# A three-layer graph network on one core: attention summed over an edge list instead of over dense 1250 x 1250 strips

## The diff under test

The first layer still counts edges densely, in the same windows, but the counts are not stored to memory any more. Inside its first part `front` now also makes **edge lists**. The edges are sorted by destination tile, each tile's list is padded to whole pairs of 128-edge chunks, and 88 pairs (176 chunks of 128 slots) are the fixed total. For each of the 160 columns of 125 edges DVE writes a one-hot of the slot's place in its chunk (`lo`, 8 columns in one instruction) and two one-hots of the chunk scaled by source and key (`hi`, 320 instructions), and PE multiplies them into two [128 x 176] tables, in 20 parts of 8 matmuls between the transforms. W is first copied from one place in memory to another before it is loaded, and x turned (`xT`) and other tiles share space. The sums of W2 with q2 and k2 move from the first part to the windows of tiles 1 to 9. ACT and POOL split the normed x into high and low parts (`xH`, `xL`) at the end of the stage.

`attention_heads` and `second_layer` are replaced by one function, `relation_layer`, which is called twice (fl_ with four heads, sl_ with one):

- It transforms x in 60 units of 18 float32r matmuls for all heads at once. ACT copies each result, adds a column of ones (for the sum of weights) and the k logit, and SP stores the unit to `d_xr`, one row of 776 or 772 float32 per relation and node.
- The maxima are made through the mask as before: 120 in fl, 30 in sl.
- Each destination's q logit minus its maximum is brought to the slots by small matmuls (`pick`, 22 pieces of 8 chunks) with a one-hot of the destination row that is loaded as a broadcast (`d_dl`). In fl these run among the pairs, in sl in the transforms.
- POOL gathers, for each of the 176 chunks, 128 rows of `d_xr` with an indirect transfer into a ring of 16 chunks that overlays `xH` and `xL`. DVE forms the logits of a quad of four chunks (`alpha`) and ACT takes the exponential. DVE makes weighted one-hots [128 x 125], for each head and chunk, and PE multiplies them with the gathered rows, two chunks into one pair of PSUM banks. DVE adds each pair to the accumulator of its tile at an address read from the pair table.

The core of the diff (`front`'s list part, then the new function's sum over pairs):

```diff
+            sp.dma_start(d_w0, w0).then_inc(w0_copied, 16)
...
+            sp.wait_ge(w0_copied, 16)
...
-                    for r in range(R):
-                        us = slice(r * NT, (r + 1) * NT)
-                        sp.dma_start(d_C[us, :, g * CG:(g + 1) * CG].rearrange("u p n -> p u n"), C[:, g % 2, us])\
-                          .then_inc(counts_out[g % 2], 16)
...
+            def list_hots(b):
+                if b >= LR:
+                    v.wait_ge(list_used, b - LR + 1)
+                i_c = io[0:P, 0:CH].rearrange("p (o n) -> p o n", o=1).to_broadcast([P, LB, CH])
+                k = lo[:, b * LB:(b + 1) * LB].rearrange("p (t o) -> p t o", o=1).to_broadcast([P, LB, CH])
+                v.tensor_tensor(lo_hot[:, b % LR], i_c, k, ALU.is_equal).then_inc(lo_made, 1)
+                for c in range(b * LB, (b + 1) * LB):
+                    for a, val in enumerate((idf[:, 0], key)):
+                        v.tensor_scalar(hi_val[:, c % (LR * LB), a], io[0:P], hi[:, c:c + 1], val[:, c:c + 1], ALU.is_equal, ALU.mult)\
+                         .then_inc(hi_made, 1)
...
+            for i in range(XR):
+                pool.wait_ge(xs_out[i], 32 * len([k for k in range(NU) if k % XR == i]))
+            pool.wait_ge(xr_done, NU)
+            for c in range(NCH):
+                if c >= 4 * QR and c % 2 == 0:
+                    pool.wait_ge(pair_done, (c - 4 * QR) // 2 + 1)
+                pool.indirect_dma_start(rows(c // 4)[:, c % 4], None, d_xr,
+                                        bass.IndirectOffsetOnAxis(ap=edge_row[:, c:c + 1], axis=0)).then_inc(gathered[c // 4 % QR], 16)
...
+            for q in range(NQ + 2):
+                if q < NQ:
+                    g = piece_before(q)
+                    if g is not None:
+                        hot_rows(g)
+                    alpha(q)
+                if 1 <= q <= NQ:
+                    weighted_hot(q - 1)
+                    if first and q < NQ:
+                        plain_hot(q)
+                if q >= 2:
+                    p = 2 * (q - 2)
+                    if p % 8 == 0:
+                        ts = kit.tiles_of(pair_tile, p, 8, DVE)
+                    for i in range(2):
+                        add_pair(p + i, ts[(p + i) % 8])
+                if q < NQ and q % 2 and piece_before(q - 1) is not None:
+                    take_picked(piece_before(q - 1))
...
+                for c in (2 * p, 2 * p + 1):
+                    r = rows(q)[:, c % 4]
+                    for a in range(2):
+                        o = ps[0:P, 2 * (p % PR) + a]
+                        if first:
+                            for s in range(HH):
+                                mm = pe.matmul(o[:, s * (W + 2):(s + 1) * (W + 2)], hot[:, q % 2, c % 4, a * HH + s],
+                                               r[:, a * SW + s * (W + 2):a * SW + (s + 1) * (W + 2)], start=(c % 2 == 0 and s == 0),
+                                               stop=(c % 2 == 1), skip_group_check=True)
```

More of the change, by code:

```diff
@@ L46 @@
 GROUPS = [(0, 500), (500, 500), (1000, 250)]
-HALF = N // 2
-HT = HALF // P
-ZC = FH + 2
+NPAIR = (E + NT * (2 * CH - 1)) // (2 * CH)
+NCH = 2 * NPAIR
+NQ = NCH // 4
+QR = 4
+PIECE = 8
+PW = PIECE * CH
+NPIECE = NCH // PIECE
+WHY = "a pair's tile is counted from the ends of nine tiles where the table is made"
 class Kit:
@@ L251, in _ @@
             sp.dma_start(spans[:], d_span.rearrange("(o m) t -> o m t", o=1).to_broadcast([NW, 2, NG])).then_inc(span_in, 16)
[L252 to L257, removed]
+            for u in range(RG):
+                load(NT + u)
             sp.wait_ge(bounds_made, 1)
@@ L290, in _ @@
                 sp.wait_ge(s_out[i], 32 * UNITS // 2)
[L291 removed]
+            sp.wait_ge(dst_out, 16)
             for i in range(GR):
@@ L1596, in _ @@
-            for t in range(HT, NT):
-                take(t)
-                variance(t)
-                if t > HT:
-                    scale_and_shift(t - 1)
-            scale_and_shift(NT - 1)
+            if first:
+                for q in range(U):
+                    for h in range(H):
+                        masked_max(q, h)
+                make_rows()
+            else:
+                for c in range(FC):
+                    weight_low(0, c)
+                for k, (b, j) in enumerate(units):
+                    if j >= NT - FC and b + 1 < NB:
+                        weight_low(b + 1, j - (NT - FC))
+                    if FIRST_MAX <= k < FIRST_MAX + U:
+                        masked_max(k - FIRST_MAX, 0)
+                    if k == PICK_AT - 1:
+                        make_rows()
+                    g = k - PICK_AT
+                    if 0 <= g < EARLY:
+                        hot_rows(g)
+                    if 1 <= g <= EARLY:
+                        take_picked(g - 1)
@@ new lines, in _ @@
+            v.wait_ge(added, NPAIR)
+            v.tensor_scalar(zr[:], acc_seg[:, :, K0:NSEG, W], Z_EPS, None, ALU.add).then_inc(zr_made, 1)
+            v.wait_ge(zr_made, 1)
+            link(v.reciprocal(zr[:], zr[:]))
+            if first:
+                for t in range(NT + 2):
+                    if t < NT:
+                        take(t)
+                    if 1 <= t <= NT:
+                        elu(t - 1)
+                    if t >= 2:
+                        low(t - 2)
+            else:
+                v.wait_ge(pre_made, NT)
+                for t in range(NT):
+                    take(t)
+                    variance(t)
+                    if t:
+                        scale_and_shift(t - 1)
+                scale_and_shift(NT - 1)
```

1603 lines of the change are left out of this document (717 added, 886 removed).

## The program it belongs to

```python
x = layernorm(x + gcn(x, W, b))                  # degree-normalised sum over edges, self loops added
h = elu(rgat(x, W1, q1, k1, b1, heads=4))        # 4 heads of 192 columns
x = layernorm(x + rgat(h, W2, q2, k2, b2, heads=1))

def rgat(x, W, q, k, b, heads):
    xr = einsum('nd,rdf->rnf', x, W)             # one transform per relation
    oi, oj = xr[etype, dst], xr[etype, src]
    alpha = leaky_relu(oi @ q + oj @ k, 0.2)     # one logit per edge and head
    e = exp(alpha - segment_max(alpha, dst)[dst])
    a = e / (segment_sum(e, dst)[dst] + 1e-16)
    return segment_sum(a * oj, dst) + b          # weighted sum over the edges of a destination
```

## Baseline

| | |
|---|---|
| median of 3 runs | 1785.6 us (1782.56 to 1792.41) |
| profiled execution | 1783.22 us, its span 1781.4 us |
| PE busy | 1589.1 us (89%) in 10121 matmuls |
| DVE busy | 1240.1 us (70%) in 1980 instructions |
| ACT, POOL busy | 580.8 us (33%), 98.2 us (6%) |
| transfers | 297.80 MB, 16 transfer engines busy 54.3% on SP's queue |

### One profiled run, no edit

How to read it: one execution, slowest core, us unless ns; L and a number is a source line. 1 busy time by engine, 2 the same in 40 slices (tenths; PEclk the granted TensorE clock), 3 DMA queues, 4 the chain that set the end, 5 groups by cost and what they waited for, 6 DMA issues and landing times. The chain is left out here.

```text
span 1781.4 us, 27924 instructions
## 1 busy us (share of the span) xinstructions
PE 1589.1 (89%) x10121; PEld 1403.0 (79%) x10121; DVE 1240.1 (70%) x1980; ACT 580.8 (33%) x876; POOL 98.2 (6%) x58
## 2 busy tenths in 40 slices
PE   4999788978878799799979997959999989999996
PEld 4675354545548799799979997957999989999996
DVE  7346766656418999998999899943664275656774
ACT  2332122323312443354335434423222232224522
POOL 1000000000013001300310040000000000000000
PEclk8999899999988899999989998978999999999998
DMA  8674043245466655566366654426776646645652
GB/s 210 230 244 146 10 95 80 81 90 114 87 187 178 194 177 195 178 207 229 97 195 189 208 174 143 130 79 198 221 236 212 229 163 212 212 169 197 209 205 79
DMA packets 175693, 297.80 MB, mean 167 GB/s; under 512 B 35787, under 2 KB 118093, under 8 KB 175061
## 3 DMA queue, kind: packets, MB, share of 16 engines
q1 hardware_dynamic: 175476, 296.04, 54.3%
q10 hardware_dynamic: 96, 0.12, 0.0%
HBM read 227.41 MB, written 68.70 MB: 166 GB/s over the span
## 5 line engine op out<-in xcount | busy, mean ns | idle before, releaser
L1091 PE MATMUL ah_ps<-ah_xr,ah_T 125*125 125x194 f32 x2400 | 406.4, 333 | 41.2 <-issue 37.8
L1091 PEld LDWEIGHTS ah_ps<-ah_xr,ah_T 125*125 125x125 f32 x2400 | 403.0, 191 | 43.6 <-issue 38.6
L1666 PE MATMUL sl_ps<-sl_masks,sl_wH 125*125 125x256 f32 x1800 | 322.8, 282 | 10.6 <-DVE sl_wL L1506 9.6
L1666 PEld LDWEIGHTS sl_ps<-sl_masks,sl_wH 125*125 125x125 f32 x1800 | 275.6, 187 | 12.6 <-DVE sl_wL L1506 6.4
L923 ACT ACTIVATE ah_T<-ah_T,ah_kq 125x625 f32<-125x625 f32 x240 | 195.9, 817 | 223.6 <-DVE ah_T L1021 223.6
L1666 PE MATMUL sl_ps<-sl_masks,sl_wL 125*125 125x256 f32 x900 | 253.7, 282 | 0.0
L1004 DVE CUSTOM_DVE_ANT_0 ah_dump<-ah_krow,ah_gap 125x1250 bf16<-125x1250 f32 x120 | 206.1, 1781 | 14.5 <-DMA ah_krow<-ah_d_k 14.4
L1021 DVE SCALAR_TENSOR_TENSOR ah_T<-ah_rows,ah_k_rest 125x625 f32<-125x625 f32 x240 | 211.0, 881 | 0.4
L1028 DVE SCALAR_TENSOR_TENSOR ah_T<-ah_T,ah_cnt 125x625 f32<-125x625 f32 x240 | 192.4, 802 | 19.1 <-DMA ah_cnt<-d_C 17.4
L1666 PEld LDWEIGHTS sl_ps<-sl_masks,sl_wL 125*125 125x125 f32 x900 | 168.5, 187 | 0.0
L612 PE MATMUL fr_ps<-fr_col_hot,fr_row_hot 125*128 x516 | 119.0, 364 | 42.7 <-DVE fr_col_hot L406 38.1
(11 more groups left out here) (189 smaller groups left out, 2057.5 us busy)
## 6 DMA issues: line engine op xcount, KB each, us to landing
sl_masks<-sl_d_xr SPq DMA_DIRECT2D x60, 768.0 KB, 4.3
ah_gap<-d_gap SPq DMA_DIRECT2D x120, 312.5 KB, 3.6
ah_cnt<-d_C SPq DMA_DIRECT2D x240, 156.2 KB, 3.8
sl_d_xr<-sl_xs SPq DMA_DIRECT2D x60, 384.0 KB, 4.1
ah_rows<-ah_d_rows SPq DMA_DIRECT2D x24, 625.0 KB, 5.2
fr_raw<-in_w SPq DMA_DIRECT2D x36, 384.0 KB, 5.9
d_gap<-fr_gap SPq DMA_DIRECT2D x30, 312.5 KB, 2.5
d_C<-fr_C SPq DMA_DIRECT2D x15, 625.0 KB, 10.7
```

The source lines that it names most:

```text
L1091: mm = pe.matmul(o, T[:, g % TR, t * P:(t + 1) * P], xr[:, r, j], start=(first and t % 2 == 0), stop=final, skip_group_check=True)
L1666: mm = pe.matmul(flat[:, u * TW:(u + 1) * TW], a[:, i % AR, ts], xr[:, i % LR, x, fs], start=(first and u % 2 == 0 and q == 0), stop=(last ...
```

## Measured

The kernel now needs 6.6% less time.

The changed kernel takes 1669.4 us (median of 4 runs, 1667.9 to 1672.9) against 1787.6 for the kernel before on the same chips: a ratio of 0.934, 95% interval 0.931 to 0.937. The forecast was 1698 with a range of 1610 to 1860, and faster with a chance of 0.66. The profiled execution spans 1666.0 us against 1781.4.

What follows compares the result with a forecast made beforehand. Before: DVE paced the heads' strips, PE bound the second layer, and the first layer's windows were PE and its sequencer. Stages of 568 + 596 + 530 gave a span of 1694 us, so 1698 forecast, range 1610 to 1860.

Steps and rivals of the forecast that it cites:

- +62 forecast: First layer: stage grows from 506 to 568 us, by 26 until W1's turning, 28 for list parts, 8 at the end.
- The start of W1's turning: First layer: the turning of W1 starts at 77 us in place of 51.0, +26.
- The reason given for the late x tiles: First layer: W's copy goes ahead of x for 7.7 us, so the last four x tiles come at about 36.
- The second reason: First layer: degree one-hots, with a ring of two, wait for PE; 8 batches take 17.6 us, until 59.
- The list parts: First layer: the other 18 parts, 144 matmuls at 0.198 us on PE, add 28 us, with DVE hidden.
- 596 forecast: Four heads: 687 falls to 596 us: 228 until the first picks, 321 for the sum, 47 for the rest.
- 1.1 us of hand-overs: Four heads' sum: added to DVE's work per quad, taken between 0 and 1.46, giving 7.3 us a quad.
- three signs of being wrong: DVE waits for gathers in fl too, its 776-element additions take much over 0.85 us, or POOL is solid with descriptor work.
- lock-out rival: POOL and DVE shut each other out: a gather's issue holds DVE; 1738 us at 1.0 a quad, up to 1951; 12%.
- slow-gather rival: POOL writes each chunk's descriptors too slowly; total 1144 + 352 g, crossing 1781.4 at 1.81 us a chunk; 28%.
- 530 forecast: Second layer: 588 falls to 530 us: +245 for transform and picks, 10, 229 for gathers, 35, and 11.
- The step that the gather is the bound: Second layer's sum: gathers at 1.30 us a chunk, 5.2 a quad, 229 us, bound it, against DVE's 4.0 a quad.

Runs made afterwards that it cites:

- the control: The changed kernel with the first layer's window table in 16-bit numbers in place of 32-bit; 1667.7 us, 0.933 of the kernel before.

## Afterwards

### Why the prediction was right, and where its steps were not

**First layer, +62 forecast, +55 measured.** The start of W1's turning held (78.9 against 77). The reason given for the late x tiles was half right: the delay is there, but 12.8 us of it go by letting x pass SP's wait and W's loads, with the copy's bytes (7.7 us in the forecast) still ahead of x. The second reason held: the eight batches of degree one-hots wait until x is turned and then take 17.3 us, as forecast.

```profile
40.03 17.30 DVE L422 TENSOR_TENSOR fr_h<-fr_io,fr_keys 125x2000 bf16<-125x2000 f16 x8 [19.80 <-PE fr_ps L791]
```

The stretch from there to the first window grew by 17 us, not 28, and the windows with the end by 10, not 8. The list parts cost 23.4 us on PE where the forecast put 28, and W's product costs 5.3 us less than before (73.6 against 78.9) at a granted clock of 0.98 against 0.94 in the earlier trace rows. The rows of the changed kernel (79 to 209):

```profile
L763 PE MATMUL fr_ps<-xL,fr_C 128*125 128x384 f32 x216 | 73.6, 498 | 0.0
L432 DVE TENSOR_SCALAR fr_col_hot<-fr_io,fr_keys 125x176 f16<-125x176 f16 x144 | 45.8, 318 | 0.0
...
L799 PE MATMUL fr_ps<-fr_col_hot,fr_gap 125*128 125x352 f16 x145 | 23.4, 314 | 0.0
```

and of the kernel before (51 to 164):

```profile
L575 PE MATMUL fr_ps<-fr_w,xT 128*125 128x384 f32 x217 | 78.9, 523 | 0.0
```

The list one-hots follow each other every 0.24 us, not 0.16, and that cost next to nothing: DVE is busy for 109 us beside PE's 129.8 of 130.

**Four heads, 596 forecast, 581 measured.** Nearly all of the difference is the sum, 321 against 299. DVE's work was priced well: 258 us busy, 5.9 a quad against 6.0 to 6.2. The step that failed is that a quad takes DVE's work plus 1.1 us of hand-overs, with the gathers hidden. DVE is idle for 0.9 us of a quad, and 0.47 of that (20.5 us of the sum) is the wait for gathers:

```profile
L1313 DVE SCALAR_TENSOR_TENSOR fl_al<-xL,fl_early 128x16 f32<-128x16 f32 x22 | 3.9, 178 | 15.1 <-DMA xL<-fl_d_xr,edge_row 15.1
...
L1313 DVE SCALAR_TENSOR_TENSOR fl_al<-xH,fl_early 128x16 f32<-128x16 f32 x20 | 3.5, 177 | 5.5 <-DMA xH<-fl_d_xr,edge_row 5.4
```

Another 0.33 are short waits ahead of the pairs' additions (14.7 us, the row of L1348 above); that is what the hand-overs come to. DVE itself had stretched the gathers, by 0.43 us each on average (1.38 against the median's 0.95), 1.7 a quad. So the 1.1 us came close by luck: the hand-overs were put too high and the wait for gathers at nothing. Two of the forecast's three signs of being wrong came true, DVE's waiting for gathers in the heads and a POOL filled with gathers. The forecast's lock-out rival named the mechanism, with the wrong engine as the victim; its price, 20 to 23 us in all (the control's 295.0 or 297.4 to 274.5), lies inside the forecast and not beyond it. On the scale of the slow-gather rival, POOL's 1.69 us a gather in the heads is not far from the 1.81 at which the gain was gone; in the second layer it was PE's pace.

**The misread row.** PE's 16 matmuls a quad in the heads were priced at 0.171 us each, 2.7 us, and the second layer's quad at 2.7 too. The earlier trace rows shows 40 records in 6.84 us, but the earlier trace rows has 2400 of them for 240 strips of five matmuls: two records each, 0.34 us a matmul. (The 10121 that the table of the time before calls matmuls are records too.) So PE's quad is 5.5 us in the heads without the picks and 5.3 in the second layer. The same slip made the forecast say that DVE paced the strips of before: at ten records PE needed 1.7 us a strip, more than DVE's 1.5.

**Second layer, 530 forecast, 523 measured.** The step that the gather is the bound, at 5.2 us a quad, failed: PE is, at 5.3. The sum came out only 5 us over the forecast by luck, because the two prices happen to lie that close. The gather's price itself, bounded by nothing but plain transfers, was nearly right: 1.25 us for POOL alone, 1.29 with whole rows, against 1.30. The 22 picks cost PE some 0.79 us each in place of 1.7, 20 us less, of which 8 show at the transform's end. One of them on the chain that ended last of the changed kernel, between two units of the transform:

```profile
1301.62 0.79 PE sl_ps L1510 x8
1302.41 3.25 PE sl_ps L1494 x18
```

The first pair starts 9 us later than forecast, since DVE waits for the second quad's gathers before it makes the first quad's one-hots, and the norm at the end takes 13 us less. With the one-hots put ahead of that wait the first pair starts 4.9 us earlier. The wait in the changed kernel:

```profile
1396.99 0.16 DVE L1313 SCALAR_TENSOR_TENSOR sl_al<-xH,sl_early 128x4 f32<-128x4 f32 x1 [4.72 <-DMA xH<-sl_d_xr,edge_row]
```

### What to carry to other kernels

Before a matmul is priced from a group of rows, divide the count of the rows by the count of matmuls in the code: a float32 matmul can stand there twice. Where POOL issues gathers, look for DVE operations with both inputs in SBUF beside them: moving one input to PSUM freed POOL without making DVE's operation any shorter, and moving the work to ACT freed both. And a total that comes out right shows little about its terms: two of three stages here were bound by another engine than the one in the sum.

### What was not expected of the hardware

A gather of 128 rows cost POOL 0.95 us and 0.30 until the next one, whether a row had 1552 or 3104 bytes (1544 or 3088 in the second layer). A gather that began beside a DVE operation of 2.24 us with two SBUF inputs lasted up to 3.0 us; with one input in PSUM the means stayed at 0.97 to 1.03 us beside an operation of the same length, and at 0.96 to 1.0 beside one of 1.19 us. Sixteen ACT operations of 125 elements, 385 ns each by their rows, overlap to 4.74 us.
